# A one-core MoE kernel whose opening is reordered: first-layer weights, pathway gathers, and the first layer of group 0

## The chip, the cores and the metric

One core of a Trainium2 chip. The core has five engines that each run their own instruction list: TensorE (PE, with weight loads as PEld), VectorE (DVE), ScalarE (ACT), GpSimd (POOL) and SyncE (SP); semaphores order them, and 16 DMA engines move data. The metric is the device time of one execution in microseconds; the result is stated as a median of several runs.

## The reference, cut to what matters

Two sequences of 1024 tokens (2048 tokens, 256 features). A conditioning part makes six views of each token and mixes them in a two-layer network; a top-2 mixture of 8 experts follows and is added to the input.

```python
h = _ln(x, pw_g[pathway_ids], pw_b[pathway_ids])
h = _ln(h, cp_g[compartment_ids], cp_b[compartment_ids])
t = _ln(x, tm_g[time_steps], tm_b[time_steps])
m = x + _mlp_ln(memory_state, ...)[:, None, :]
n = x + _mlp_ln(noise_state, ...)[:, None, :]
r = x + _mlp_ln(resource_state, ...)[:, None, :]
s = _ln(x, ms_g[scale_type], ms_b[scale_type])
w = jax.nn.softmax(aw)
cat = jnp.concatenate([w[0] * h, w[1] * t, w[2] * m, w[3] * n, w[4] * r, w[5] * s], axis=-1)
return _mlp_ln(cat, int_W1, int_b1, int_W2, int_b2, int_g, int_be)
...
x = x + _L0_ffn_ref(_L0_cond_ref(...), ...)   # router, top-2, silu(gate) * up, down
```

## The kernel before, in words

The 2048 tokens are 16 tiles of 128, taken two at a time as 8 groups (`groups`: 0 and 1 written out, 2 to 5 in a loop, 6 and 7 written out). For a group VectorE and GpSimd normalise x (`norm_x`, `rstd_c_and_x`), VectorE applies the pathway rows that GpSimd has gathered (`pathway`, L924), ScalarE normalises again (`norm_h`), TensorE turns both results by transposes (`flip_tokens`, `flip_pathway`), ScalarE copies them out (`turned_x`, `turned_h`), TensorE picks the small gains by a one-hot matmul (`gains_of`), VectorE multiplies (`gained`, L961), and the three products are split into a high half (ScalarE, `input_high`, L696) and a low half (GpSimd, `input_low`, L488). `first_layer` (L1263) multiplies them with the first-layer weights w1, also split in halves, adds the plain-x term (`w1x`) and a table of constant terms, and `second_layer` follows. Routing and the expert slots come after the last group, from about 150 us on; this part is outside the change.

The opening, before group 0, makes what all groups share. Six blocks of w1 are scaled by the softmax weights (`mix`): five by ScalarE (L668), one by VectorE. ScalarE rounds three of them to 16 bits (L673) and GpSimd makes their low parts (L538). VectorE sums three blocks to `w1x` (L875, L876). A side network of three small two-layer nets on the batch's states runs over PE, ScalarE, VectorE (`side_norm`, `side_columns` with L852 to L854) and GpSimd (the power `side_rs`), and is written into the bias rows (`side_bias`). `table` (L1229) multiplies all bias rows with w1, and VectorE splits the result in three parts (L1027 to L1031). The gains are split into three parts by ScalarE (L650, L662) and VectorE (`gain_parts` L881, `gain_low` L885).

Every engine works through its list in order, so the order is written by hand. SP's list starts with 19 loads; the last of them is issued at L355. After it stands a loop that waits for each group's gathers and passes them on; VectorE waits for what SP passes on.

```python
for g in range(NG):
    sp.wait_ge(pw_dma[g], 16 * GT)
    sp.sem_inc(pw_ready, 1)
```

In the same loop, at g equal to 1, SP issues the loads of the first expert's weights (L366); ScalarE first needs them in group 1. GpSimd issues the gathers (`gather_pw`, L414), one for each tile: four at the start, the others between its own steps. On PE, `keep_warm` (L1223) issues matmuls whose results nobody reads; 12 of them stand in the opening.

## Time and profile before

| | us |
|---|---|
| median of 3 runs | 497.18 (497.08 to 497.61) |
| the profiled execution, its own time | 496.34 |
| its span | 494.6 |
| busy: PE / DVE / ACT / POOL | 427.9 / 283.0 / 215.0 / 238.5 |
| first layer of group 0 starts on PE | 45.60 |
| group 1 starts on PE | 61.22 |

The span is the time from the first to the last instruction of the profiled execution. Engines run beside each other, so busy times don't add up to it. A timeline lists an engine's instructions in order, equal neighbours merged; the bracket behind a row is the time for which the engine stood idle before it, and what ended that.

### The profile page before, as it was taken

To read this page: it belongs to the slowest core of one execution; us is meant where nothing else is said; L and a number is where in the kernel's file an instruction comes from. 1 tells how busy PE (TensorE), PEld (TensorE's weight loads), DVE (VectorE), ACT (ScalarE), POOL (GpSimd) and SP (SyncE) were. 2 spreads that over 40 slices of the span, in tenths; PEclk is the share of its full clock that TensorE was granted. 3 is DMA by queue.
4 is the path that set the end of the run, shared out by engine and by line. 5 is a ranking of instruction groups with operands and counts; after the bars stand their busy time and mean duration, and the time that the engine had idled before them with its cause. 6 is when DMAs were issued, how large, how long until landed. Compare 5 with 4: busy or idle time off the path is not lost.

```text
span 494.6 us, 15150 instructions
## 1 busy us (share of the span) xinstructions
PE 427.9 (87%) x5204; PEld 382.6 (77%) x5205; DVE 283.0 (57%) x582; ACT 215.0 (43%) x361; POOL 238.5 (48%) x276
## 2 busy tenths in 40 slices
PE   2537897989898898999999999997799998999980
PEld 2225675767775488999999999996799997999970
DVE  2179898989745845555555555555255557233320
ACT  2171354645555014545454545454245555333320
POOL 5356787776775457575143423241242344334221
PEclk9959898989999899999999999999799999999995
DMA  7994244110002253554554244424415422212110
GB/s 227 318 378 168 85 144 165 43 31 29 20 27 61 112 192 95 202 163 129 159 148 136 35 137 139 140 38 136 139 23 150 130 35 28 24 23 21 21 23 11
DMA packets 17836, 52.98 MB, mean 107 GB/s; under 512 B 2838, under 2 KB 11414, under 8 KB 15484
## 3 DMA queue, kind: packets, MB, share of 16 engines
q1 hardware_dynamic: 9564, 38.49, 22.6%
q0 software_dynamic: 8240, 14.03, 14.4%
q8 instruction: 24, 0.39, 0.4%
q14 instruction: 8, 0.07, 0.0%
HBM read 45.83 MB, written 8.91 MB: 111 GB/s over the span
## 4 chain that ended last, share of the span: by engine, by line
PE 59%; issue 2%; DVE 1%; DMA 1%; ACT 0%; POOL 0%; POOLq 0%; DVEq 0%; ACTq 0%
PE bank L1411 38%; PE bank L1421 17%; PE bank L1398 2%; PE bank L1389 1%; DVE area_h L1181 1%; DMA out<-area_n,idx_end 1%; PE bank L1223 1%; PE bank L1384 1%; DVE area_h L1186 0%; POOL out L619 0%; ACT area_h L779 0%; ACT area_h L773 0%; ACT area_n L788 0%; DVE scatter_i L1170 0%; DVE slot_gate L1173 0%
## 5 line engine op out<-in xcount | busy, mean ns | idle before, releaser
L1411 PE MATMUL bank<-area_h,w_hi 128*128 128x128 f16 x2240 | 193.6, 220 | 9.0 <-issue 4.6
L1411 PEld LDWEIGHTS bank<-area_h,w_hi 128*128 128x128 f16 x2240 | 152.7, 99 | 11.8 <-DVE area_h L1181 5.1
L1411 PE MATMUL bank<-area_h,w_lo 128*128 128x128 f16 x1120 | 155.1, 220 | 0.0
L1421 PE MATMUL bank<-w_hi,area_h 128*128 128x256 f16 x560 | 103.2, 273 | 0.6 <-DVE area_h L1186 0.6
L779 ACT ACTIVATE area_h<-area_h 128x512 f16<-128x512 f32 x70 | 44.1, 630 | 122.1 <-DVE area_h L1181 108.1
L1411 PEld LDWEIGHTS bank<-area_h,w_lo 128*128 128x128 f16 x1120 | 86.9, 99 | 0.0
L1000 DVE SCALAR_TENSOR_TENSOR w_lo<-staged,w_hi (+1 forms) x64 | 60.8, 986 | 41.7 <-ACT w_hi L677 41.6
L1421 PE MATMUL bank<-w_lo,area_h 128*128 128x256 f16 x280 | 76.4, 273 | 0.0
L606 POOL DMA_INDIRECT out<-area_n,idx_now x33 | 57.8, 1750 | 27.1 <-POOL area_n L600 27.1
L598 POOL COPY idx_now<-scatter_i 128x1 int32 (+1 forms) x33 | 9.5, 289 | 114.1 <-DMA out<-area_n,idx_now 114.1
L1186 DVE TENSOR_TENSOR area_h<-area_h 128x512 f16<-128x512 f32 x70 | 48.1, 688 | 25.2 <-ACT area_h L779 25.2
L677 ACT ACTIVATE w_hi<-staged (+1 forms) x64 | 53.0, 842 | 18.2 <-issue 18.2
L1421 PEld LDWEIGHTS bank<-w_hi,area_h 128*128 128x128 f16 x560 | 54.9, 98 | 6.6 <-DVE area_h L1186 0.9
L1181 DVE SCALAR_TENSOR_TENSOR area_h<-bank,area_h 128x512 f32<-128x512 f32 x70 | 47.9, 684 | 17.1 <-PE bank L1411 14.6
L773 ACT ACTIVATE area_h<-bank 128x512 f32<-128x512 f32 x70 | 40.8, 583 | 34.8 <-PE bank L1411 34.8
L586 POOL DMA_INDIRECT area_x<-c_rows,gather_i x40 | 41.8, 1044 | 25.3 <-issue 13.9
L1078 DVE COPY area_h<-bank 128x512 f16<-128x512 f16 x36 | 15.2, 423 | 63.1 <-PE bank L1398 63.1
L1278 PE MATMUL bank<-w_hi 128*128 128x256 f16 (+1 forms) x192 | 34.9, 280 | 11.0 <-POOL w_hi L488 9.7
L420 POOL TENSOR_TENSOR rstd<-var_eps,neg_half 128x2 f32<-128x2 f32 (+1 forms) x19 | 17.6, 924 | 37.2 <-DVE neg_mean L950 29.8
L488 POOL TENSOR_TENSOR w_hi<-w_hi 128x512 f16<-128x512 f32 (+1 forms) x24 | 30.5, 1289 | 4.4 <-ACT w_hi L696 4.4
L1278 PEld LDWEIGHTS bank<-w_hi 128*128 128x128 f16 x192 | 19.0, 100 | 17.7 <-issue 9.4
L1252 PE MATMUL bank<-ident,area_n 128*128 128x128 f32 x96 | 15.8, 290 | 19.2 <-ACT area_n L630 14.6
(197 smaller groups left out, 571.0 us busy)
## 6 DMA issues: line engine op xcount, KB each, us to landing
staged<-in_moe_w SPq DMA_DIRECT2D x16, 1536.0 KB, 7.1
c_rows<-w_lo SPq DMA_DIRECT2D x8, 256.0 KB, 2.2
w_lo<-in_int_w SPq DMA_DIRECT2D x1, 1536.0 KB, 14.8
area_h<-in_x SPq DMA_DIRECT2D x1, 1536.0 KB, 22.1
area_x<-in_x_cols SPq DMA_DIRECT2D x5, 256.0 KB, 2.7
w_hi<-in_mlp_w SPq DMA_DIRECT2D x1, 768.0 KB
w_hi<-in_id_rows SPq DMA_DIRECT2D x1, 768.0 KB, 18.6
area_x<-in_x_cols SPq DMA_DIRECT2D x1, 768.0 KB, 23.6
```

The lines of the kernel that those rows point to most:

```text
L488: pool.tensor_tensor(in_lo[:, ds(g & 1, 1), cut].rearrange("p a k n -> p (a k) n"), inputs[:, cut], in_hi[:, ds(g & 1, 1), cut].rearrange( ...
L586: pool.indirect_dma_start(slot_x[:, s, :], None, c_dram, bass.IndirectOffsetOnAxis(ap=gather_i[:, s:s + 1], axis=0))\
L606: pool.indirect_dma_start(out, bass.IndirectOffsetOnAxis(ap=idx_now[:], axis=0), y_now, None, compute_op=ALU.add).then_inc(scattered, 16)
L677: act.activation(w_hi[:, ds((q & (NBUF * NPC - 1)) * PW, PW)], staged[:, ds((q & (NPC - 1)) * PW, PW)], ACT.Copy, scale=W_SCALE).then_inc( ...
L773: act.activation(silu_g[:, h, :], ps_gate[h][:, :], ACT.Silu, scale=1.0 / W_SCALE).then_inc(silu_done, 1)
L779: act.activation(h_hi[:, h * HF:(h + 1) * HF, :], hidden[:, h, :].rearrange("p (c n) -> p c n", c=HF), ACT.Copy).then_inc(h_hi_done, 1)
L1000: v.scalar_tensor_tensor(w_lo[:, at], staged[:, ds((q & (NPC - 1)) * PW, PW)], W_SCALE, w_hi[:, at], ALU.mult, ALU.subtract).then_inc(lo_s ...
L1181: v.scalar_tensor_tensor(hidden[:, h, :], ps_up[h][:, :], H_SCALE / W_SCALE, silu_g[:, h, :], ALU.mult, ALU.mult).then_inc(hidden_done, 1)
L1186: v.tensor_tensor(h_lo[:, h * HF:(h + 1) * HF, :], hidden[:, h, :].rearrange("p (c n) -> p c n", c=HF), h_hi[:, h * HF:(h + 1) * HF, :], A ...
L1278: mm(ps_mid[:, f], w[:, n, k, cut], part, start=(n + k + i == 0), stop=False)
L1411: last = mm(ps[:, f * P:(f + 1) * P], part[:, col:col + P], rows[:, xp * KC + k, :], start=(i == 0), stop=(i == 3 * KC - 1))
L1421: last = mm(y, hid[:, f, :], w[:, at:at + D], start=(f + i == 0), stop=(f == FC - 1 and i == 2))
```

## The change

It touches the opening and group 0 only. The DMA list of SP is reordered: group 0's x comes earlier, the one-hot ids are loaded in two parts, and w1 leaves SP's list. ScalarE issues w1's loads itself, in three parts, at the start of its list, loads the silu table early, and scales all six blocks of w1 before it treats the side network. The low parts of w1 go from GpSimd to VectorE, the sum `w1x` from VectorE to GpSimd. GpSimd issues two gathers at the start instead of four and the others at later places. VectorE waits on the gathers' own semaphores for groups 0 to 3. In VectorE's list the gained inputs of group 0, `norm_x(1)` and `pathway(1)` move ahead of the side bias, and the x variance of group 2 moves ahead of the table. On PE, group 0 no longer calls `first_layer` for one half of the outputs after the other: `opening_layer` runs both halves together, in two banks, part by part, with the router bias, the side transposes, the table, the gains and the x transposes of group 1 in between. The three parts of `keep_warm` in the opening, 4 matmuls each, become one of 2.

The diff, cut to its core:

```diff
-        ps_side_y = bank[5][0:SB, 0:D]
+        mid_first = ps_mid[:, 0], bank[3][:, GW:2 * GW]
+        flip_second = bank[7][:, :].rearrange("p (k n) -> p k n", k=KC)
+        ps_side_y = bank[7][0:SB, 2 * P:2 * P + D]
...
 @block.sync
+            sp.dma_start(x_sb[:, 0:GT], x_tiles[:, 0:GT]).then_inc(x0_in, 16)
             for dst, src in ((state_sb, state_t), (side_w1, mlp_w1), (cols, mlp_cols)):
                 sp.dma_start(dst[:], src).then_inc(side_in, 16)
-            sp.dma_start(x_sb[:, 0:GT], x_tiles[:, 0:GT]).then_inc(x0_in, 16)
             sp.dma_start(gain_f, gains).then_inc(gains_in, 16)
+            sp.dma_start(codes[:, :], row_codes).then_inc(hot_in, 16)
+            sp.dma_start(id_sb[:, first], id_rows[:, first]).then_inc(hot_in, 16)
...
-            sp.dma_start(w1, int_w1).then_inc(w1_in, 16)
             sp.dma_start(bias_sb[:, 0:3, :, :], bias_t).then_inc(bias_in, 16)
-            for dst, src in ((codes[:, :], row_codes), (id_sb, id_rows)):
-                sp.dma_start(dst, src).then_inc(hot_in, 16)
+            sp.dma_start(x_tr[:, 0:1], x_groups[:, 0:1]).then_inc(x_tr_dma[0], 16)
...
+            sp.dma_start(id_sb[:, later], id_rows[:, later]).then_inc(hot2_in, 16)
...
 @block.gpsimd
             gather_pw(range(0, GT))
             pool.memset(neg_half[:], -0.5).then_inc(exponent_ready, 1)
-            gather_pw(range(GT, 2 * GT))
-            pool.wait_ge(exponent_ready, 1)
-            rstd_c_and_x(-1, 0, 1)
...
             const(pool.iota(trash_i[:], pattern=[[1, 1]], base=T + 1, channel_multiplier=1))
+            pool.wait_ge(exponent_ready, 1)
+            rstd_c_and_x(-1, 0, 1)
...
             pool.tensor_copy(ident16[:], ident[:]).then_inc(consts_ready, 1)
+            gather_pw(range(2, 5))
...
-            gather_pw([4])
             rstd_h(0)
-            gather_pw(range(5, 7))
-            rstd_c_and_x(-1, 1, 3)
+            pool.wait_ge(w1_scaled, 6)
+            pool.tensor_tensor(w1x, w1[:, 2], w1[:, 3], ALU.add).then_inc(w1_summed, 1)
+            pool.wait_ge(w1_summed, 1)
+            pool.tensor_tensor(w1x, w1x, w1[:, 4], ALU.add).then_inc(w1_ready, 1)
+            gather_pw([5])
+            input_low(0, 0)
+            input_low(0, 1)
             pool.wait_ge(side_var, 1)
             pool.tensor_tensor(side_rs[:], side_ve[:], neg_half[0:SB, 0:1], ALU.pow).then_inc(side_rstd, 1)
-            gather_pw([7])
-            for i, block_i in enumerate((1, 5, 0)):
-                pool.wait_ge(w1_high, i + 1)
-                pool.tensor_tensor(w1_lo[:, i], w1[:, block_i], w1_hi[:, i], ALU.subtract).then_inc(w1_low, 1)
-            gather_pw([8])
-            for n in range(3):
-                input_low(0, n)
+            rstd_c_and_x(-1, 1, 3)
+            input_low(0, 2)
...
-            gather_pw(range(9, 11))
+            gather_pw([6, 7])
             rstd_h(1)
-            gather_pw([11])
+            gather_pw([8])
+            rstd_c_and_x(-1, 2, 5)
+            gather_pw([9, 10, 11])
             groups(pool, group)
...
 @block.scalar
+            act.dma_start(w1[:, 0:2], int_w1[:, 0:2]).then_inc(w1_in, 16)
+            act.dma_start(w1[:, 5:6], int_w1[:, 5:6]).then_inc(w1_in, 16)
+            act.dma_start(w1[:, 2:5], int_w1[:, 2:5]).then_inc(w1_late_in, 16)
+            def scale_w1(i):
+                act.activation(w1[:, i], w1[:, i], ACT.Copy, scale=mix[:, 14 + i:15 + i]).then_inc(w1_scaled, 1)
             act.wait_ge(mix_diff, 1)
             act.activation(mix[:, 6:12], mix[:, 0:6], ACT.Exp).then_inc(mix_exp, 1)
+            act.wait_ge(mix_exp, 1)
+            act.activation(silu_first[:], mix[:, 6:7], ACT.Silu)
+            act.wait_ge(mix_ready, 1)
+            act.wait_ge(w1_in, 16 * 2)
+            for i in (1, 5, 0):
+                scale_w1(i)
+            for n, block_n in enumerate((1, 5, 0)):
+                act.wait_ge(w1_scaled, n + 1)
+                act.activation(w1_hi[:, n], w1[:, block_n], ACT.Copy).then_inc(w1_high, 1)
             act.wait_ge(gains_in, 16)
             act.activation(gains3, gain_f, ACT.Copy).then_inc(gain_part, 1)
+            act.wait_ge(w1_late_in, 16)
+            for i in (2, 3, 4):
+                scale_w1(i)
+            act.wait_ge(gain_rest, 1)
+            for q in (2, 1):
+                act.activation(gains3[32 * q:32 * q + 32], gain_f[32 * q:32 * q + 32], ACT.Copy).then_inc(gain_part, 1)
...
             norm_h(0)
-            act.wait_ge(mix_ready, 1)
-            act.wait_ge(w1_in, 16)
-            for i in (1, 5, 0, 2, 3):
-                act.activation(w1[:, i], w1[:, i], ACT.Copy, scale=mix[:, 14 + i:15 + i]).then_inc(w1_scaled, 1)
...
             input_high(0, 0, 2)
+            turned_h(0)
             input_high(0, 2, 3)
-            turned_x(1)
             norm_h(1)
+            turned_x(1, flip_second)
             groups(act, group)
...
 @block.vector
             def side_bias():
...
+                chain(v.tensor_tensor(router_b, router_b, ps_router_b, ALU.add))
...
-            def w1_sums():
...
+            def w1_low_parts():
+                for i, block_i in enumerate((1, 5, 0)):
+                    dve.wait_ge(w1_high, i + 1)
+                    v.tensor_tensor(w1_lo[:, i], w1[:, block_i], w1_hi[:, i], ALU.subtract).then_inc(w1_low, 1)
...
             def pathway(g, ranked=-1):
...
-                dve.wait_ge(pw_ready, g + 1)
+                if isinstance(g, int) and g < 4:
+                    dve.wait_ge(pw_dma[g], 16 * GT)
+                else:
+                    dve.wait_ge(pw_ready, g + 1)
...
             pathway(0)
+            dve.wait_ge(hot_in, 32)
+            hot_columns(slice(0, 2 * GW))
             gain_low()
+            w1_low_parts()
+            gained(0, 0)
+            gained(0, 1)
             dve.wait_ge(x1_in, 16)
             variance_x_c(1, -1)
             side_norm()
-            w1_rest_scaled()
+            gained(0, 2)
             side_columns()
-            hot_columns(slice(0, 2 * GW))
+            norm_x(1)
+            pathway(1)
             side_bias()
-            for n in range(3):
-                gained(0, n)
-            w1_sums()
-            norm_x(1)
+            dve.wait_ge(hot2_in, 16)
+            hot_columns(slice(2 * GW, T))
+            dve.wait_ge(x_in, 16)
+            variance_x_c(2, -1)
             dve.wait_ge(table_done, 1)
...
 @block.tensor
+            def opening_layer():
+                pe.wait_ge(xturn_ready, 1)
+                for n in range(2):
+                    pe.wait_ge(in_lo_ready, n + 1)
+                    for f in range(KC):
+                        input_part(0, mid_first[f], f, n)
+                pe.wait_ge(x_tr_dma[0], 16)
+                pe.wait_ge(w1_ready, 1)
+                x_part(0, mid_first[0], 0)
+                router_bias()
+                side_flip()
+                x_part(0, mid_first[1], 1)
+                pe.wait_ge(bias_in, 16)
+                table(range(0, 3), True, False)
+                pe.wait_ge(w1_scaled, 6)
+                pe.wait_ge(bias_ready, 1)
+                table(range(3, 6), False, True).then_inc(table_done, 1)
+                gains_of(1)
+                flip_tokens(1, flip_second)
+                pe.wait_ge(in_lo_ready, 3)
+                for f in range(KC):
+                    input_part(0, mid_first[f], f, 2)
+                pe.wait_ge(table_ready, 2)
+                for f in range(KC):
+                    table_part(0, mid_first[f], f)
...
             flip_tokens(0)
-            keep_warm(4)
+            keep_warm(2)
+            pe.wait_ge(hot_ready, 1)
+            pe.wait_ge(gain_part, 3)
+            pe.wait_ge(gains_low, 1)
+            gains_of(0)
             pe.wait_ge(side_silu, 3 * KC)
...
-            keep_warm(4)
             flip_pathway(0)
-            keep_warm(4)
-            pe.wait_ge(bias_in, 16)
-            pe.wait_ge(w1_scaled, 3)
-            table(range(0, 3), True, False)
-            side_flip()
...
-            pe.wait_ge(w1_ready, 1)
-            pe.wait_ge(w1_low, 3)
             groups(pe, group)
```

## Rows read from the trace of the kernel before

**Rows 1.** Stretches, busy us (count) PE, PEld, DVE, ACT, POOL; PEclk, DMA share, GB/s
```profile
0.00:25.88 25.88, 9.43 (x36) 5.29 (x37) 4.52 (x15) 4.88 (x11) 10.40 (x30) 0.95 0.91 271
...
25.88:45.60 19.72, 10.62 (x44) 7.31 (x44) 16.61 (x32) 10.47 (x16) 12.43 (x13) 0.71 0.87 327
...
180.00:494.60 314.60, 290.86 (x4342) 279.62 (x4340) 155.32 (x238) 139.32 (x231) 120.36 (x137) 0.97 0.36 94
```

**Rows 2.** SP's timeline: start us, duration us, engine, line, operation, destination<-source
```profile
10.21 15.50 SPq L355 DMA_DIRECT2D area_x<-in_x_cols  x1
...
27.49 0.82 SPq L366 DMA_DIRECT2D staged<-in_moe_w  x2
```

**Rows 3.** VectorE's timeline; in brackets idle time before, and its releaser
```profile
12.14 1.14 DVE L921 TENSOR_SCALAR area_n<-area_h,mean_var,rstd 128x256 f32<-128x256 f32 x2 [0.92 <-POOL rstd L420]
...
13.20 1.20 DVE L881 TENSOR_TENSOR w_lo<-w_lo 96x1024 f32<-96x1024 f32 x1
...
25.88 0.69 DVE L931 TENSOR_TENSOR area_n<-area_n,area_x 128x512 f32<-128x512 f32 x1 [11.48 <-SPq L359]
...
28.72 0.16 DVE L950 TENSOR_SCALAR neg_mean<-mean_var 128x2 f32<-128x2 f32 x1
...
30.16 0.75 DVE L891 BATCH_NORM_STATS2 stats<-area_h 128x6 f32<-128x256 f32 x2
...
32.53 0.14 DVE L847 TENSOR_SCALAR side_ve<-side_mv 6x1 f32<-6x1 f32 x1
...
35.26 4.37 DVE L853 TENSOR_TENSOR w_lo<-w_lo 6x256 f32<-6x256 f32 x1
...
39.66 0.41 DVE L854 TENSOR_TENSOR w_lo<-w_lo 6x256 f32<-6x256 f32 x1
...
47.80 0.41 DVE L1027 CAST table<-bank 96x256 bf16<-96x256 f32 x1
...
49.52 0.42 DVE L1031 TENSOR_TENSOR table<-w_lo,table 32x256 bf16<-32x256 f32 x1
...
55.28 1.28 DVE L961 TENSOR_TENSOR w_hi<-area_n,bank 128x512 f32<-128x512 f32 x2
```

**Rows 4.** ScalarE's timeline, 11 to 59 us
```profile
11.32 1.06 ACT L650 ACTIVATE w_lo<-w_lo 96x1024 bf16<-96x1024 f32 x1 [6.46 <-DMA w_lo<-in_gains]
...
32.03 1.93 ACT L668 ACTIVATE w_lo<-w_lo,mix 128x512 f32<-128x512 f32 x3
...
55.97 0.81 ACT L709 ACTIVATE w_lo<-bank,cols 128x256 f32<-128x256 f32 x2
...
57.30 1.68 ACT L696 ACTIVATE w_hi<-w_hi 128x1024 f16<-128x1024 f32 x2
```

**Rows 5.** GpSimd's timeline, 4 to 63 us
```profile
4.16 0.97 POOL L414 DMA_INDIRECT area_x<-in_pw_table,pw_idx  x1 [0.30 <-issue]
...
35.96 3.38 POOL L538 TENSOR_TENSOR w_lo<-w_lo,w_hi 128x512 f16<-128x512 f32 x3
...
58.44 4.27 POOL L488 TENSOR_TENSOR w_hi<-w_hi 128x512 f16<-128x512 f32 x3 [0.34 <-ACT w_hi L696]
```

**Rows 6.** TensorE's timeline, 34 to 44 us
```profile
34.79 3.95 PE L1229 MATMUL bank<-w_lo,w_hi 128*96 128x256 f32 x12
...
41.19 2.75 PE L1229 MATMUL bank<-w_lo,w_hi 128*96 128x256 f32 x12
```

**Rows 7.** DMA issues: count, KB each, median us from issue to landing
```profile
area_x<-in_pw_table,pw_idx POOLq DMA_INDIRECT x1, 9.6
...
area_h<-in_x SPq DMA_DIRECT2D x1, 1536.0 KB, 22.1
...
staged<-in_moe_w SPq DMA_DIRECT2D x2, 1536.0 KB, 13.0
```

**Rows 8.** Line L414: ns of an issue (min/median/max), then us to landing
```profile
L414 POOL DMA_INDIRECT area_x<-in_pw_table,pw_idx x16: 946/1022/1184, 2.7 to 68.5; - x16
...
DMA to landing us min/median/max: 3.2/5.5/11.9
```

More of the change, by code:

```diff
@@ L102, in moe_program @@
         mix = sb("mix", [P, 20], F32)
+        silu_first = sb("silu_first", [P, 1], F32)
         area_x = sb("area_x", [P, NS * D], F32)
@@ L504, in group @@
             def group(g):
-                rstd_c_and_x(g - 1, g + 2, g * 2 + 5 if not isinstance(g, int) or g < NG - 1 else g * 2 + 4)
                 opening = isinstance(g, int) and g == 0
+                if not opening:
+                    rstd_c_and_x(g - 1, g + 2, g * 2 + 5 if not isinstance(g, int) or g < NG - 1 else g * 2 + 4)
                 if opening:
@@ L727, in group @@
                     turned_x(g + 1)
+                if opening:
+                    silu(g)
                 if isinstance(g, int) and g == 1:
@@ L734, in group @@
                     norm_c(g - 1)
-                if opening:
-                    silu(g)
                 if has(g + 1):
@@ L1031, in _ @@
             v.tensor_tensor(table3[64:96], table_f[64:96], table3[64:96], ALU.subtract).then_inc(table_ready, 1)
-            dve.wait_ge(router_b_done, 1)
-            chain(v.tensor_tensor(router_b, router_b, ps_router_b, ALU.add))
-            pathway(1)
-            hot_columns(slice(2 * GW, T))
-            dve.wait_ge(x_in, 16)
             dve.sem_inc(topk_step, 6)
             def group(g):
-                variance_x_c(g + 2, g - 1)
+                opening = isinstance(g, int) and g == 0
+                if not opening:
+                    variance_x_c(g + 2, g - 1)
                 if has(g - 2):
@@ L1237, in side_flip, with router_bias @@
                 last.then_inc(side_t_done, 1)
+            def router_bias():
+                pe.wait_ge(w2_in, 32)
+                pe.wait_ge(side_var, 1)
+                for k in range(KC):
+                    mm(ps_router_b, cols[:, 10 + k:11 + k].to_broadcast([P, P]), router_sb[:, k, :],
+                       start=(k == 0), stop=(k == KC - 1))
             def gains_of(g):
@@ L1261, in flip_pathway, with x_part, input_part, table_part @@
                 flip(flip_h, h1, hflip_done)
+            def x_part(g, mid, f):
+                for k in range(KC):
+                    mm(mid, w1x[:, k, f * P:(f + 1) * P],
+                       x_tr[:, ds(g & (NXT - 1), 1), k * GW:(k + 1) * GW].rearrange("p a n -> p (a n)"),
+                       start=False, stop=False)
+            def input_part(g, mid, f, n):
+                for k in range(KC):
+                    hi, lo = (part[:, ds(g & 1, 1), n * KC + k].rearrange("p a n -> p (a n)") for part in (in_hi, in_lo))
+                    for i, (w, part) in enumerate(((w1_hi, hi), (w1_hi, lo), (w1_lo, hi))):
+                        mm(mid, w[:, n, k, f * P:(f + 1) * P], part, start=(n + k + i == 0), stop=False)
+            def table_part(g, mid, f):
+                mm(mid, table3[:, f * P:(f + 1) * P], onehot[:, ds(g * GW, GW)], start=False, stop=True)\
+                    .then_inc(mid_done, 1)
             def first_layer(g, f):
-                cut = slice(f * P, (f + 1) * P)
                 for n in range(3):
@@ L1312, in group @@
                     flip_tokens(g + 1)
-                first_layer(g, 0)
                 if opening:
-                    gains_of(1)
-                    flip_tokens(g + 1)
-                if has(g + 1) and not opening:
+                    opening_layer()
+                else:
+                    first_layer(g, 0)
+                if has(g + 1):
                     flip_pathway(g + 1)
-                first_layer(g, 1)
-                if opening:
-                    flip_pathway(g + 1)
+                if not opening:
+                    first_layer(g, 1)
                 if has(g - 1):
@@ L1341, in _ @@
             last.then_inc(side_y_done, 1)
-            keep_warm(4)
             flip_pathway(0)
-            keep_warm(4)
-            pe.wait_ge(bias_in, 16)
-            pe.wait_ge(w1_scaled, 3)
-            table(range(0, 3), True, False)
-            side_flip()
-            pe.wait_ge(hot_ready, 1)
-            pe.wait_ge(gain_part, 3)
-            pe.wait_ge(gains_low, 1)
-            gains_of(0)
-            pe.wait_ge(w1_scaled, 5)
-            pe.wait_ge(w1_rest, 1)
-            pe.wait_ge(bias_ready, 1)
-            table(range(3, 6), False, True).then_inc(table_done, 1)
-            pe.wait_ge(w2_in, 32)
-            for k in range(KC):
-                last = mm(ps_router_b, cols[:, 10 + k:11 + k].to_broadcast([P, P]), router_sb[:, k, :],
-                          start=(k == 0), stop=(k == KC - 1))
-            last.then_inc(router_b_done, 1)
-            pe.wait_ge(w1_ready, 1)
-            pe.wait_ge(w1_low, 3)
             groups(pe, group)
```

60 lines of the change are left out of this document (19 added, 41 removed).

## Prediction

> **What bounds the kernel now.** I read the stages first [rows 1]. After 180 us TensorE is busy for 290.86 of 314.6 us, and nothing there is touched. The first 45.6 us look different: TensorE is busy for 9.43 of the first 25.88 us and 10.62 of the next 19.72, while the DMA engines are busy for 91% and 87%. So the opening is bound by arrivals and by waits, and the question is which wait ends last. The DMA queue's own timeline [rows 2] answers it: the issue at L355, the last of the input loads, occupies SP from 10.21 to 25.71. SP's list is strictly in order, and behind that issue stands the loop that passes the gathers on (wait for `pw_dma[0]`, increment `pw_ready`). VectorE's timeline [rows 3] shows the victim: `pathway(0)` at L931 starts at 25.88 after 11.48 us idle, released by SP's L359. The data was there long before: the second gather was issued at 4.16 [rows 5] and took 9.6 us [rows 7], so it landed at 13.8. From 25.88 on, one chain of VectorE, GpSimd, ScalarE and TensorE steps leads to group 1. I take as the mark the first low half that GpSimd makes for group 1, L488 at 58.44 [rows 5]: from there both kernels run the same group loop, and what the opening wins or loses is read there.
>
> **Where pathway(0) goes: time A.** It waits on the gathers directly now, but stands behind `gain_parts`, which needs ScalarE's copy of the gains. In ScalarE's list that copy now stands behind six operations of the first w1 blocks. The gains land at 11.32 [rows 4]. Ahead of or beside them now move up to 1.57 MB of w1, issued by ScalarE (w1 was behind the gains before); at the 271 GB/s of the first stretch [rows 1] that is at most 5.8 us. So the gains land between 11.3 and 17.1; I take the middle, 14.2, because two queues now fill at once. The three scalings of the first blocks take 1.93 [rows 4] and the three roundings as long by the same row, so the first half of w1 has to be in by 10.4 to stay hidden; at 271 GB/s it needs 2.9 us alone. Then the copy, 1.06 [rows 4], and `gain_parts`, 1.20 [rows 3]: A = 14.2 + 2.3 = 16.5, bounds 13.6 and 19.4. The gather's own landing, 13.8, moves by at most the same 5.8 to 19.6; it has fewer tiles beside it, and I leave it hidden.
>
> **From A to the mark**, in order:
> 1. `pathway(0)` costs 3.0 (25.88 to 28.88, first and last row [rows 3]); `hot_columns`, moved ahead, about 0.5 (0.69 for a wider operation of its kind, L931); `gain_low` 1.2, as L881. A + 4.7.
> 2. `w1_low_parts` moves from GpSimd to VectorE, `w1x` from VectorE to GpSimd, so both run two-input operations side by side. Alone VectorE's three cost 0.69 each. But L853, 6x256, took 4.37 beside GpSimd's L538 (three in 3.38), where its twin L854 took 0.41 [rows 3, 5]. So I let GpSimd's two, 1.13 each, come in between: 4.3 instead of 2.1. A + 9.0. ScalarE's last scalings and gain copies run beside this and hide under it; if they ran late, the wait would show at `gain_low`.
> 3. `gained(0,0)` and `(0,1)`: 1.28 as in L961 [rows 3]. A + 10.3. TensorE's `gains_of(0)` and side matmuls lie beside steps 2 and 3.
> 4. Two branches. VectorE: x variance and `side_norm`, 2.5 (30.16 to 32.67, [rows 3]), `gained(0,2)` 0.64: A + 13.4. GpSimd: ScalarE's wider rounding 1.1 [rows 4], then two `input_low` at 1.42 (a third of 4.27, [rows 5]), and only then the side power, 0.6 by estimate: A + 14.8. GpSimd ends last.
> 5. `side_columns`: three operations of 0.41 by L854, 1.3 with their gaps, when alone; before, the last two ran from 35.26 to 40.07 because of L853 [rows 3]. I take 1.3 plus one GpSimd operation of 1.42: A + 17.5; bounds 16.1 and 20.0.
> 6. `norm_x(1)` 1.14 and `pathway(1)` 3.0, which now stand ahead of `side_bias` (four small operations, 0.16 each by L950): A + 22.3. The issues of gathers 2, 3 and 4 are moved behind GpSimd's constants, some 5 us later; with the worst landing of 11.9 [rows 8] they would still be in by 25, against a need at A + 18.6 = 35.
> 7. Second half of the table on TensorE. L1229 took 2.75 in one place and 3.95 in another, soon after TensorE had been idle [rows 6]; the granted clock averages 0.71 of full speed between 25.88 and 45.6, so part of that stretch was at the lower level, 1.2 GHz [rows 1]. `keep_warm` shrinks from 12 to 2, but there is more work beside it; I take 2.75. A + 25.1. VectorE's x variance for group 2 and second `hot_columns` hide under this; they wait for `x_in`, landed 22.1 us after an issue just ahead of L355, so by 32 [rows 2, 7], against A + 22.3 = 38.8. That cover is 6 us.
> 8. Table copies 2.1 (47.80 to 49.94, [rows 3]): A + 27.2. The last matmuls of layer one, some 0.3 by estimate, run behind: the interleaving in two banks puts the rest of layer one ahead of this wait, where it costs nothing. ScalarE's silu and `turned_h` take 1.3 (55.97 to 57.30), the wider rounding 1.1 (two thirds of 1.68, [rows 4]): A + 30.0. `gained(1,·)` (1.28) ends before that.
>
> So the mark falls at 16.5 + 30.0 = 46.5 instead of 58.44: 11.9 us earlier. GpSimd's gathers 6 to 11, some 1.0 to 1.2 each [rows 8], lie in its waits; the last three end about when the rounding does, with no cover to spare. The MoE weights: SP issues the two halves at 27.49, 13.0 us to landing [rows 2, 7], so they are in by about 41, ahead of group 1's split even at 46.5. Some 5 us of cover remain, and the total of bytes is unchanged.
>
> **The sum.** The profiled execution took 496.34 us (span 494.6 and 1.74 around it); minus 11.9 is 484.4. The median of the runs, 497.18, stands 0.84 above that execution: 485.3.
>
> **Range.** Best: gains at 11.3 (2.9 less), no lock in steps 2 and 5 (3.6 less): 478.8. Worst: A at 19.6 (3.1 more), side columns as before (2.6), cold table (1.2): 492.2. I take 479.5 to 491.
>
> **Rivals.**
> - *The gathers pay for w1* (0.20). If the three issuing engines share evenly, pathway(0) waits for its gather until 19.6: 488.4. For: the DMA share is already 91% [rows 1]. Against: only two tiles stand in the queue instead of four. The Trainium skill, "DMA: Bandwidth & Descriptors", section "Issuing engines are not separate DMA queues", states that DMAs issued by several engines run on the same 16 DMA engines and interleave, so a further issuer saves issue time only; by that rule this rival holds. The trace of before has no load on ScalarE's queue to test it on.
> - *The gathers hold GpSimd* (0.05). Five of them now stand ahead of the mark in GpSimd's list while VectorE works. If each were held as L853 was, 4.0 us over its twin for three GpSimd operations, so 1.3 each [rows 3, 5], that is 6.6 us: 491.9. Against: all 16 issues took 0.95 to 1.18 [rows 8], also those beside a busy VectorE. The Trainium skill, "SBUF — State Buffer", section "SBUF: two separate sides", warns that a GpSimd-issued DMA can be starved of descriptors by VectorE; by that rule this rival holds, and the issue times here do not show it.
> - *ScalarE is caught as SP was* (0.06), the slower one. Its list begins with three DMA issues. If the third is held until the queues drain, as L355 was until 25.71 [rows 2], the exponential, w1 and the gains all follow: 25.7 + about 1.3 for the mix weights + 3.9 + 2.3 = 33.2 for A, the mark at 63.2, and 502 us. It turns to a loss once ScalarE comes free later than 21. Against: L355 was the 19th issue on its queue, and this is the third.
> - *It does not do what it says* (0.04): the wait that ends last is elsewhere, say in the landing of the weights for group 1, and less than 2 us stays: about 496.
>
> **How the numbers follow.** Forecast 0.65; the remaining chances as given. The likeliest time is the forecast's; the range takes in the first rival and the bounds. A difference of about 0.2%, 1 us, is what a measurement of this kernel can tell from none. Faster collects the forecast and the first two rivals and half of the last: 0.92; same 0.02; slower 0.06.
>
> **What would show it.** Right: no idle time of VectorE released by SP before L931's successor, pathway(0) between 13.6 and 19.6, the first `input_low` of group 1 near 46.5, and the distance from there to the end unchanged. Step 2 or 5 is wrong if no VectorE operation there is longer than 1 us. It is wrong as a whole if ScalarE's first scaling starts after 20, or if ScalarE waits on `stage_ready` in group 1.

## The result and the profile after

The changed kernel takes 494.44 us in the median (487.57 to 496.49, nine runs), the kernel before 497.75 beside it. The ratio is 0.9876, 95% interval 0.9829 to 0.9923; it is taken over the fast executions alone (of the nine, four lay more than 1.5% above the fastest and are left out), so it is not the quotient of the medians. Forecast was 485.3, within 479.5 to 491: the sign is right, the size is not. Some 9 us of the expected gain are missing from the end. They are not missing from the opening.

The page of the changed kernel: span, the engines' shares of the chain that ended last, the costliest group, and the instruction queue.

```profile
span 492.7 us, 15132 instructions
...
q8 instruction: 25, 0.41, 0.3%
...
PE 57%; issue 4%; DVE 2%; ACT 1%; DMA 1%; ACTq 1%; POOL 0%; DVEq 0%; POOLq 0%
...
L1453 PE MATMUL bank<-area_h,w_hi 128*128 128x128 f16 x2240 | 197.3, 223 | 15.7 <-issue 14.4
```

"issue" is time in which an engine waited for nothing that the profile shows. It has 4% of the chain here; in the kernel before it had 2%, and the same group (its L1411) showed 9.0 us of idle time, 4.6 of it "issue". That is the first hint of where the gain went. First, though, the opening, by stretches (columns as in [rows 1]) up to the first pathway product and from there to the mark:

```profile
0.00:15.80 15.80, 3.45 (x16) 3.42 (x18) 4.27 (x15) 8.61 (x15) 9.20 (x30) 1.00 0.90 296
15.80:45.63 29.83, 22.63 (x125) 15.22 (x123) 25.97 (x60) 11.94 (x24) 20.67 (x23) 1.00 0.91 317
```

TensorE is now busy for 22.63 of the 29.83 us to the mark, at the full granted clock. SP's timeline, to be read beside [rows 2]:

```profile
9.82 11.20 SPq L361 DMA_DIRECT2D area_x<-in_x_cols  x1
21.30 2.77 SPq L372 DMA_DIRECT2D staged<-in_moe_w  x2
```

SP is still held by its last load, for 11.2 us instead of 15.5. But VectorE no longer stands behind that. Its timeline, which answers to [rows 3]:

```profile
14.66 1.22 DVE L896 TENSOR_TENSOR w_lo<-w_lo 96x1024 f32<-96x1024 f32 x1 [2.68 <-ACT w_lo L676]
15.80 0.68 DVE L949 TENSOR_TENSOR area_n<-area_n,area_x 128x512 f32<-128x512 f32 x1
...
20.46 4.07 DVE L891 TENSOR_TENSOR w_lo<-w_lo,w_hi 128x512 f16<-128x512 f32 x3
24.45 1.27 DVE L979 TENSOR_TENSOR w_hi<-area_n,bank 128x512 f32<-128x512 f32 x2
...
29.74 1.92 DVE L873 TENSOR_SCALAR w_lo<-w_lo,side_mv,side_rs 6x256 f32<-6x256 f32 x1 [1.00 <-POOL side_rs L545]
31.70 0.41 DVE L874 TENSOR_TENSOR w_lo<-w_lo 6x256 f32<-6x256 f32 x1
...
33.46 0.69 DVE L949 TENSOR_TENSOR area_n<-area_n,area_x 128x512 f32<-128x512 f32 x1
...
40.31 0.42 DVE L1050 CAST table<-bank 96x256 bf16<-96x256 f32 x1 [0.61 <-PE bank L1249]
...
41.85 0.41 DVE L1054 TENSOR_TENSOR table<-w_lo,table 32x256 bf16<-32x256 f32 x1
```

The first pathway product starts at 15.80 instead of 25.88, and VectorE's longest wait from there to the mark is the 1.00 us at 29.74. ScalarE's timeline ([rows 4]) has its three new DMA issues, 0.42 to 0.46 us each, and the copy of the gains:

```profile
0.80 0.42 ACTq L654 DMA_DIRECT2D w_lo<-in_int_w  x1
...
1.72 0.45 ACTq L656 DMA_DIRECT2D w_lo<-in_int_w  x1
...
13.57 1.06 ACT L676 ACTIVATE w_lo<-w_lo 96x1024 bf16<-96x1024 f32 x1 [1.99 <-DMA w_lo<-in_gains]
```

GpSimd's timeline ([rows 5]) has the longest gather issue, the low halves of group 0 with the side power behind them, and the mark:

```profile
15.17 1.53 POOL L420 DMA_INDIRECT area_x<-in_pw_table,pw_idx  x1 [0.30 <-issue]
...
26.91 2.26 POOL L494 TENSOR_TENSOR w_hi<-w_hi 128x512 f16<-128x512 f32 x2 [2.07 <-ACT w_hi L715]
29.13 0.58 POOL L545 TENSOR_TENSOR side_rs<-side_ve,neg_half 6x1 f32<-6x1 f32 x1
...
45.63 3.93 POOL L494 TENSOR_TENSOR w_hi<-w_hi 128x512 f16<-128x512 f32 x3
```

The mark stands at 45.63 instead of 58.44, 12.8 us earlier; 46.5 was forecast. So the lead is lost behind it. To find the place, both kernels are cut at the same points of their work. An expert slot is one tile of up to 128 tokens of one expert; VectorE's `product` (L1201, L1181 before), which multiplies gate and up, runs 70 times, twice for each of 35 slots. The first stretch goes from product 0 to 37, the next to 41, then to 55, and the last to the end. The changed kernel:

```profile
172.30:324.00 151.70, 150.37 (x2283) 145.33 (x2281) 88.33 (x135) 77.56 (x127) 67.39 (x73) 1.00 0.45 125
324.00:355.04 31.04, 19.79 (x251) 18.74 (x249) 9.67 (x16) 8.97 (x14) 9.07 (x12) 0.84 0.38 109
355.04:413.39 58.35, 57.76 (x872) 55.55 (x869) 34.96 (x52) 31.50 (x51) 20.79 (x28) 1.00 0.33 75
413.39:492.70 79.31, 62.10 (x892) 59.18 (x892) 22.44 (x38) 21.19 (x38) 18.98 (x24) 0.91 0.15 17
```

The kernel before, the same four:

```profile
183.01:334.67 151.66, 150.36 (x2283) 145.32 (x2281) 88.31 (x135) 77.33 (x127) 67.27 (x71) 1.00 0.44 126
334.67:359.83 25.16, 19.32 (x251) 18.21 (x249) 9.58 (x15) 8.84 (x14) 6.50 (x9) 0.86 0.42 128
359.83:418.09 58.26, 57.76 (x872) 55.58 (x869) 34.94 (x52) 31.37 (x51) 21.90 (x28) 1.00 0.33 75
418.09:494.60 76.51, 60.41 (x892) 57.62 (x892) 22.43 (x38) 21.18 (x38) 23.88 (x30) 0.93 0.19 21
```

The second column is a stretch's length: the first and the third agree to 0.1 us, the second is 5.9 us longer after the change, the fourth 2.8. Ahead of product 0 the lead had already shrunk from 12.8 to 10.7 (183.01 less 172.30). TensorE's waits in the expert slots (310 to 460 us) of the changed kernel, line, releaser, total, times, longest:

```profile
PE bank L1453 <- issue: 14.4, 3, 7.0
```

and of the kernel before:

```profile
PE bank L1411 <- issue: 4.6, 1, 4.6
PE bank L1411 <- DVE area_h L1181: 3.1, 2, 1.8
```

The two waits put down to L1181 are 1.23 and 1.84 us long and stand at 336.24 and 419.43, in the same two slots as the first and the third pause of the changed kernel. TensorE's timeline of the changed kernel at its three pauses:

```profile
324.06 0.27 PE L1463 MATMUL bank<-w_hi,area_h 128*128 128x256 f16 x1
328.60 0.61 PE L1453 MATMUL bank<-area_h,w_hi 128*128 128x128 f16 x4 [4.27 <-issue]
...
331.74 0.39 PE L1453 MATMUL bank<-area_h,w_hi 128*128 128x128 f16 x4
...
345.42 0.61 PE L1453 MATMUL bank<-area_h,w_hi 128*128 128x128 f16 x4 [6.99 <-issue]
...
415.95 0.40 PE L1453 MATMUL bank<-area_h,w_hi 128*128 128x128 f16 x4 [3.16 <-issue]
```

Each of these pauses is paid twice: for some 3 us behind it (behind the third from 1 us after its end on) four matmuls take 0.61 to 0.63 instead of 0.39 us. The granted clock of the second stretch averages 0.84, so part of it was at the lower level, 1.2 GHz; ahead of that part TensorE had stood idle. The three places are slot 19, slot 20 and slot 28. Worked out from the reference, the experts fill 5, 10, 3, 1, 3, 5, 1 and 7 slots. So slot 19 is the first of the fifth expert and slot 28 the first of the eighth, each behind an expert that fills one slot and whose inner loop is jumped over; slot 20 follows TensorE's jump back to the head of its outer loop (`for four`, four experts in a pass).

**Theory:** TensorE waits for its own program there. The change leaves out 10 warming matmuls, each a weight load and a matmul, and adds one wait: in the compiled programs everything of TensorE from the end of the opening on stands 19 instructions earlier. **Rivals:** the slots come 13 us earlier and their fetches meet other transfers (timing); or such pauses differ from one execution to the next (chance).

### The profile page after: what moved, and what is told of

Read it like the earlier page. It is cut to its first block, busy times and chain, and to the rows that moved or that the text cites. A ratio compares the mean times of both kernels' runs of the same rounds, so it can differ in the third digit from the quotient of the medians.

```text
span 492.7 us, 15132 instructions
## 1 busy us (share of the span) xinstructions
PE 427.8 (87%) x5194; PEld 384.0 (78%) x5195; DVE 279.9 (57%) x582; ACT 216.3 (44%) x363; POOL 235.1 (48%) x275
## 3 DMA queue, kind: packets, MB, share of 16 engines
q1 hardware_dynamic: 9532, 36.92, 21.5%
## 4 chain that ended last, share of the span: by engine, by line
PE 57%; issue 4%; DVE 2%; ACT 1%; DMA 1%; ACTq 1%; POOL 0%; DVEq 0%; POOLq 0%
PE bank L1453 37%; PE bank L1463 16%; PE bank L1440 2%; DVE area_h L1201 1%; PE bank L1431 1%; PE bank L1243 1%; DMA out<-area_n,idx_end 1%; DVE area_h L1206 1%; PE bank L1426 1%; ACT w_hi L696 0%; POOL out L627 0%; ACT area_h L794 0%; ACTq L696 0%; ACT area_n L809 0%; ACTq L311 0%
## 5 line engine op out<-in xcount | busy, mean ns | idle before, releaser
L1453 PE MATMUL bank<-area_h,w_hi 128*128 128x128 f16 x2240 | 197.3, 223 | 15.7 <-issue 14.4
L1453 PEld LDWEIGHTS bank<-area_h,w_hi 128*128 128x128 f16 x2240 | 155.3, 100 | 18.7 <-issue 15.5
L1453 PE MATMUL bank<-area_h,w_lo 128*128 128x128 f16 x1120 | 156.8, 222 | 0.0
L1453 PEld LDWEIGHTS bank<-area_h,w_lo 128*128 128x128 f16 x1120 | 88.1, 100 | 0.0
L1018 DVE SCALAR_TENSOR_TENSOR w_lo<-staged,w_hi (+1 forms) x64 | 60.9, 988 | 44.0 <-ACT w_hi L696 44.0
L614 POOL DMA_INDIRECT out<-area_n,idx_now x33 | 56.5, 1711 | 27.1 <-POOL area_n L608 27.1
L1201 DVE SCALAR_TENSOR_TENSOR area_h<-bank,area_h 128x512 f32<-128x512 f32 x70 | 48.0, 686 | 26.7 <-PE bank L1453 26.7
L594 POOL DMA_INDIRECT area_x<-c_rows,gather_i x40 | 40.2, 1004 | 25.3 <-issue 13.9
L1300 PEld LDWEIGHTS bank<-w_hi 128*128 128x128 f16 x192 | 19.0, 101 | 18.5 <-issue 11.2
L494 POOL TENSOR_TENSOR w_hi<-w_hi 128x512 f16<-128x512 f32 (+1 forms) x24 | 29.8, 1256 | 2.9 <-ACT w_hi L715 2.8
L1463 PEld LDWEIGHTS bank<-w_lo,area_h 128*128 128x128 f16 x280 | 27.4, 98 | 2.4
L426 POOL TENSOR_TENSOR rstd<-var_eps,neg_half 128x2 f32<-128x2 f32 (+1 forms) x19 | 16.5, 869 | 25.8 <-DVE neg_mean L968 18.9
```

The lines of the kernel that those rows point to most:

```text
L494: pool.tensor_tensor(in_lo[:, ds(g & 1, 1), cut].rearrange("p a k n -> p (a k) n"), inputs[:, cut], in_hi[:, ds(g & 1, 1), cut].rearrange( ...
L594: pool.indirect_dma_start(slot_x[:, s, :], None, c_dram, bass.IndirectOffsetOnAxis(ap=gather_i[:, s:s + 1], axis=0))\
L614: pool.indirect_dma_start(out, bass.IndirectOffsetOnAxis(ap=idx_now[:], axis=0), y_now, None, compute_op=ALU.add).then_inc(scattered, 16)
L1018: v.scalar_tensor_tensor(w_lo[:, at], staged[:, ds((q & (NPC - 1)) * PW, PW)], W_SCALE, w_hi[:, at], ALU.mult, ALU.subtract).then_inc(lo_s ...
L1201: v.scalar_tensor_tensor(hidden[:, h, :], ps_up[h][:, :], H_SCALE / W_SCALE, silu_g[:, h, :], ALU.mult, ALU.mult).then_inc(hidden_done, 1)
L1300: mm(mid, w[:, n, k, f * P:(f + 1) * P], part, start=(n + k + i == 0), stop=False)
```

## Experiments

Line numbers shift by a few between the variants. Where a variant's work between two points is compared, the points are the products named above.

**1. The changed kernel again**, as the yardstick for 2 to 4, which ran beside it. No edit.

> The changed kernel once more, unaltered, as the yardstick for the runs beside it. Both theories expect a ratio to the kernel before of 0.98 to 0.995 (487 to 495 us) and the lead of about 13 us at the start of the token slots (L1426 near 155). They differ in what is late after that. Code theory (TensorE waits for its own program, because every instruction from the end of the opening on stands 19 places earlier in it): the same three pauses ahead of L1453 that end on "issue", near 329, 345 and 416 us, 3 to 7 us each, some 14 us in sum. Chance theory (such pauses fall where a fetch happens to be slow in that execution): their places and lengths differ from the first profile, the sum anywhere from 4 to 14 us.

493.47 us, ratio 0.9916 (0.9882 to 0.9951). The pauses stand at the same three slots, 5.55, 6.63 and 3.03 us long. That is against chance as to where they fall; their lengths differ. The trace puts the first of them down to VectorE's split of an expert's weights (L1018), which ended 0.4 us ahead of its end. TensorE does not wait for that split: in experiment 2 the same slot starts at 326.02, before the split begins at 327.82.

**2. The program pushed back by 19 instructions.**

```diff
+        pe_pad = sem("pe_pad")
...
 @block.tensor
+            for _ in range(19):
+                pe.sem_inc(pe_pad, 1)
             pe.wait_ge(side_in, 16 * 3)
```

> The changed kernel with 19 semaphore increments put ahead of TensorE's first wait, in time in which it stands idle for the side network's weights; every later instruction of TensorE then stands where it stands in the kernel before, and no work is changed. Code theory: the pauses ahead of L1453 fall back to the one of some 4.6 us of before, the lead of 13 us stays less 2 to 4, about 485 us, ratio 0.972 to 0.982, some 8 to 10 us below the changed kernel beside it. Timing rival (the pauses come with the 13 us earlier arrival of the expert slots, when their fetches meet other transfers) and chance theory: no difference from the changed kernel beside it, pauses of 10 us or more in sum.

484.14 us, ratio 0.9744 (0.9699 to 0.9789); 9.3 us below the yardstick, by 19 instructions in idle time. The mark stands at 45.42, product 0 comes at 172.48 (172.30 in the changed kernel), and the stretches have the lengths of the kernel before, to 0.6 us:

```profile
172.48:324.15 151.67, 150.37 (x2283) 145.33 (x2281) 88.26 (x136) 77.57 (x127) 68.81 (x74) 1.00 0.44 126
324.15:349.34 25.19, 19.14 (x251) 18.09 (x249) 9.58 (x16) 8.87 (x14) 8.60 (x12) 0.86 0.46 133
349.34:407.69 58.35, 57.75 (x872) 55.59 (x869) 35.00 (x52) 31.51 (x51) 23.00 (x28) 1.00 0.33 75
407.69:483.60 75.91, 60.41 (x892) 57.61 (x892) 22.43 (x38) 21.20 (x38) 19.02 (x24) 0.93 0.15 18
```

The timing rival falls: the work comes as early as in the changed kernel, yet the pauses (1.54, 4.51 and 1.35 us) are those of before (1.23, 4.61 and 1.84).

**3. The kernel before, pulled forward by 19 instructions.**

```diff
+            for _ in range(1):
+                pe.sem_inc(pe_pad, 1)
             pe.wait_ge(side_in, 16 * 3)
...
             flip_tokens(0)
-            keep_warm(4)
+            keep_warm(2)
...
-            keep_warm(4)
             flip_pathway(0)
-            keep_warm(4)
```

> The kernel before with 10 of the 12 warming matmuls of its opening left out and one semaphore increment added at TensorE's start, so that TensorE's program from the end of the opening on stands 19 places earlier, as in the changed kernel; nothing else is changed. The warming matmuls lie in idle stretches, so the opening's end moves by under 1 us (a lower clock in the opening could cost as much as 1.5 us). Code theory: the pauses of the changed kernel turn up, 14 us instead of 4.6, and it is 6 to 10 us slower than the kernel before, ratio 1.012 to 1.020. Timing rival and chance theory: within 0.4% of the kernel before.

508.25 us, ratio 1.0239 (1.0188 to 1.0289): 10.5 us slower than the kernel before, with its opening unharmed (mark at 57.68). That is a little more than expected. Its long stretch:

```profile
338.05:371.30 33.25, 21.64 (x251) 20.54 (x249) 9.66 (x15) 8.94 (x14) 11.03 (x15) 0.79 0.39 106
```

It takes 33.25 instead of 25.16 us. From product 0 to the end it is 320.6 us instead of 311.6, 9.0 more, where experiment 2 has 9.3 less than the changed kernel. Both directions agree: the position of TensorE's program is worth some 9 us, against 12.8 for the rebuilt opening. The profiled execution is another 3.4 us behind at product 0 already (186.38 against 183.01); 2.3 of that stand in the stretch that experiment 10 looks at, and its cause is not shown.

**4. One edit of the change alone:** VectorE waits on the gathers' own semaphores, in the kernel before.

```diff
-                dve.wait_ge(pw_ready, g + 1)
+                if isinstance(g, int) and g < 4:
+                    dve.wait_ge(pw_dma[g], 16 * GT)
+                else:
+                    dve.wait_ge(pw_ready, g + 1)
```

> The kernel before with one edit of the change alone: VectorE waits for the first four groups' gathers itself and not for SyncE's word. TensorE's program is byte for byte that of before. By the working of the prediction the first pathway product then starts at the landing of the first gathers, 3 to 4 us earlier than before, but the first layer still waits for the weights scaled late in the opening, so the mark moves by 0 to 3 us and the end with it: 494 to 498 us, ratio 0.993 to 1.001. Code theory: whatever lead there is at the token slots stays to the end. Timing rival: part of it is lost in pauses ahead of the gate and up products.

485.83 us, ratio 0.9781 (0.9734 to 0.9827): a miss of the expectation by 8 us. VectorE's timeline of this variant:

```profile
13.90 0.70 DVE L934 TENSOR_TENSOR area_n<-area_n,area_x 128x512 f32<-128x512 f32 x1 [0.33 <-DMA area_x<-in_pw_table,pw_idx]
```

The pathway starts at 13.90, and the mark moves to 47.10, 11.3 of the 12.8 us. The late weights that the expectation counted on were no cause of their own: in the kernel before, ScalarE's list has `norm_h(0)` ahead of their scaling, and that waits for the pathway. With the pathway they came from 32.0 to 20.1 us. From product 0 to the end this variant takes 311.59 us, as the kernel before does, though product 0 comes 8.9 us earlier (174.11): with TensorE's program in place, an earlier arrival costs nothing there.

**5. No jump back:** experiment 2 with TensorE's outer loop written out twice.

```diff
-            with pe.Fori(0, E // NBUF) as four:
+            for four in range(E // NBUF):
...
-                        with pe.If(four < E // NBUF - 1):
+                        if four < E // NBUF - 1:
```

> The changed kernel with 19 increments at TensorE's start, as before, and TensorE's outer loop over two sets of four experts written out twice, so that its program goes on forward after the fourth expert and never jumps back over the four expert bodies; it grows from 232 to 346 KB and executes the same products. Jump theory (TensorE waits for code when a jump lands in a part of the program that isn't there yet: the jump back to the loop's head, and the forward jumps over the inner loops of the two experts that fill one slot, the fourth and the seventh): the pause of 4.5 us near 339 and the 2 us at the lower clock behind it go, 477 to 480 us, ratio 0.960 to 0.966, and the pauses at the two forward jumps stay or change by up to 3 us. Streaming rival (any passage into a new 16 KB piece of program costs, and more program costs more): the pauses stay or multiply, 484 us or above.

476.76 us, ratio 0.9595 (0.9565 to 0.9625), just below the 477 to 480 that were expected. The stretch in which the jump stood:

```profile
324.99:343.30 18.31, 16.74 (x251) 15.69 (x249) 9.62 (x15) 8.64 (x14) 6.01 (x9) 1.00 0.45 121
```

It takes 18.31 instead of 25.19 us, with the granted clock at full; the pause ahead of slot 20 is 0.31 us, though the program is half as long again. The streaming rival falls: a longer program without the jump waits less. (The `If` at the loop's end goes together with the loop; the two were not parted.)

**6 to 8. Other positions:** as 2, with 83, 147 and 211 increments.

> The changed kernel with 83 increments ahead of TensorE's first wait, a quarter of a 16 KB piece (64 B an instruction by the program's length) further than the 19. Position theory (what counts is where the jumps and their targets stand against the pieces of 16 KB): the places of the pauses stay (first slot of the fifth expert, its second, first slot of the eighth), their lengths change, the sum anywhere from 2 to 15 us and the time 480 to 496 us. Length rival (a program that is at least as long as before's has no more pauses than before's): 484 us, as with 19.

> As with 83, but 147 increments: half a piece further than the 19. Position theory: a time of its own between 480 and 496 us. Length rival: 484 us.

> As with 83, but 211 increments: three quarters of a piece further than the 19, and 45 short of a whole piece from the changed kernel's own place. Position theory: a time of its own between 480 and 496 us, nearest to the changed kernel's 493 if the long pauses reach that far. Length rival: 484 us. Should 211 increments take longer than TensorE's first idle stretch of 11.9 us, the opening starts up to 2 us later in either case.

481.04 us, ratio 0.9681 (0.9654 to 0.9708); 488.67, 0.9833 (0.9803 to 0.9863); 507.96, 1.0225 (1.0195 to 1.0254). The totals, above all the last two, can't be read as they are, since an increment on TensorE's queue is dearer than I took it for. TensorE's first matmul with 83:

```profile
13.53 1.20 PE L1241 MATMUL bank<-state_sb,w_hi 128*128 128x2 f32 x5 [13.53 <-issue]
```

and with 211:

```profile
33.21 0.98 PE L1241 MATMUL bank<-state_sb,w_hi 128*128 128x2 f32 x4 [33.21 <-issue]
```

That is 19.68 us for 128 increments, 154 ns each; with 19 the first matmul starts at 11.95. So the opening itself was late, and the position has to be read from product 0 to the end of the span: 320.4 us with none, 311.1 with 19, 307.9 with 83 (478.97 less 171.02), 311.0 with 147 (487.28 less 176.27), 319.3 with 211 (506.16 less 186.90). Longer programs are found at both ends, so length is not what counts; and 211, which is 45 short of the 256 instructions of a whole 16 KB piece (64 B each by the compiled program's length; 0.41 MB in 25 packets of the instruction queue), is nearly back at the value of none.

The expectation that the places of the pauses stay was wrong, and the miss tells more than the totals. TensorE's first pause in the second stretch, with 83 and with 147:

```profile
327.88 0.33 PE L1456 MATMUL bank<-area_h,w_hi 128*128 128x128 f16 x3 [0.72 <-issue]
```

```profile
333.10 0.40 PE L1456 MATMUL bank<-area_h,w_hi 128*128 128x128 f16 x4 [3.12 <-issue]
```

Slot 19 starts without a pause at 322.95 and 328.14; the pause comes when 61 of its matmuls have run with 83, and 30 with 147. So 64 instructions put ahead bring it 31 matmuls nearer to the slot's start, which with their weight loads are 62 instructions. With 211, another 64, it stands ahead of the slot's first matmul, 4.80 us long. These pauses are tied to a place in the length of the program and not to the work. They also show that passing such a place does wait when it comes soon behind a jump.

**9. Both together:** written out, and 83 increments.

> The two kinds of code wait taken down together: the changed kernel with TensorE's outer loop written out twice and 83 increments at its start. With the loop written out and 19 increments 476.8 us were measured; with 83 increments and the loop kept, the two forward jumps cost 0.8 us (fourth expert) and 1.2 us (seventh) less than with 19, and the first products came 1.5 us earlier. Jump theory, if these add: 473.5 to 475.5 us, ratio 0.952 to 0.957. Rival (the second copy of the experts stands elsewhere, so its forward jump behaves by its own place; nothing adds): 476 to 479 us.

474.97 us, ratio 0.9534 (0.9503 to 0.9564), the fastest of all. TensorE has no wait over 0.7 us left after 176 us. The same stretch:

```profile
323.03:340.10 17.07, 16.74 (x251) 15.82 (x249) 9.49 (x16) 8.53 (x14) 4.61 (x6) 1.00 0.41 114
```

**10. The kernel before, written out alone**, the edit of 5.

> The kernel before with its TensorE outer loop written out twice and nothing else, so that the change can be priced with the backward jump out of both kernels. Jump theory: the pause of 4.6 us at 349 and the lower clock behind it go, 6.5 to 8 us, to 489 to 491 us, ratio 0.984 to 0.987; the changed kernel with the same edit (476.8) is then 12 to 14 us below it, which is the lead of the opening whole. Rival (the written-out loop helps only behind the new opening): within 2 us of the kernel before, 495 to 498 us.

489.87 us, ratio 0.9832 (0.9796 to 0.9868). From product 0 to the end it takes 303.1 us instead of 311.6, 8.5 less. The stretch ahead of product 0, from the matmuls that place the tokens in their slots (L1384 here) to the first slot's gate and up, shows the rest:

```profile
168.91:185.64 16.73, 16.73 (x131) 13.95 (x132) 6.62 (x19) 0.60 (x1) 7.50 (x8) 0.69 0.40 142
```

That is 16.7 us at a granted clock of 0.69, with the opening of before. In the profiled execution of the kernel before the same 131 matmuls took 14.07 at 0.88, in the changed kernel 16.93 at 0.70, in experiments 2, 4 and 9 15.6 to 15.7 at 0.78. So 2.9 us of the changed kernel's lost lead stand here, and experiment 10 has 2.7 of them without the new opening. What sets the clock there stays open. With the jump back out of both and TensorE's program at one position, the change itself is worth the ratio 0.9595 of 5 against 0.9832 here: 2.4%, some 12 us.

**11. One part undone:** experiment 2 with VectorE again waiting for SP's word.

```diff
-                if isinstance(g, int) and g < 4:
-                    dve.wait_ge(pw_dma[g], 16 * GT)
-                else:
-                    dve.wait_ge(pw_ready, g + 1)
+                dve.wait_ge(pw_ready, g + 1)
```

> The changed kernel with 19 increments and one part undone: VectorE waits for SyncE's word on the first four groups' gathers, as in the kernel before. SyncE is held by its issue at L361 from 9.8 to 21.0 us, so the word comes at 21.0 to 21.3 and the first pathway product 5.5 to 6 us later than the 15.6 of the kernel with the direct wait. If the chain of the prediction holds (everything from the first pathway product to the mark waits for it), the end comes 4 to 6 us later: 488 to 490 us, ratio 0.981 to 0.986. Rival (the rest of the rebuilt opening hides that wait, since weights and gains are ready by 20 us and the gained products wait for those): 484 to 486 us.

490.09 us, ratio 0.9833 (0.9793 to 0.9874). VectorE's timeline:

```profile
21.72 0.69 DVE L947 TENSOR_TENSOR area_n<-area_n,area_x 128x512 f32<-128x512 f32 x1 [5.61 <-SPq L366]
```

The pathway starts 6.1 us later than in 2, and the mark, at 51.59, comes 6.2 later: from the pathway to the mark one chain holds, with no slack. Experiments 4 and 11 overlap: the direct wait alone gives 2.2%, the rest alone 1.7%, both 2.6%. Both go at the same wait: of the 6.9 us by which the rest alone moves the mark, 4.2 come from SP's word, which now arrives at 21.7 instead of 25.9.

## Why the prediction was wrong

**The step that failed** is the one on which the sum takes the whole 11.9 us off the end: "the distance from there to the end unchanged". The argument for it was "nothing there is touched", and no operation there is. But TensorE's program there was moved by 19 instructions, and the time of its jumps hangs on where they stand. Measured, the distance from the mark to the end went from 436.2 to 447.1 us, 10.9 more. Of these, 8.8 stand between product 0 and the end (311.6 to 320.4 us); with the position of before (experiment 2) that is 311.1. Another 2.9 stand ahead of product 0, at the lower granted clock of experiment 10; from the mark to the token slots 0.8 were won (a lead of 13.6, 155.37 instead of 168.95). Experiment 2 takes 484.14 us where 485.3 was forecast for the change, and that is in part luck: its lead at the mark is 13.0 instead of 11.9, and 2.5 of it go before product 0 (172.48 against 183.01).

**The steps up to the mark**, by their own clock from A:
- A was 16.5, measured 15.80. The gains were copied at 13.57, 0.6 before the middle that I took; the gathers were not what ended the wait: the second was issued at 5.47 and landed 8.4 later, at 13.9, where it had landed at 13.8 before.
- Step 1: +4.7, measured +4.7 (20.46). Step 2: the three low parts 4.3, measured 4.07 beside GpSimd's two sums, where 2.1 stands for three alone; they end at +8.7 instead of +9.0. Step 3: +10.3, measured +9.9.
- Step 4: GpSimd did end last, at 29.71, +13.9 instead of +14.8. The side power, put at 0.6 without a row, took 0.58. Step 5: one of the side columns was held, as taken, but the first (1.92, then 0.41 twice) and not the second as in the kernel before; +16.8 instead of +17.5.
- Steps 6 to 8: `side_bias` ends at 37.32 (+21.5; 22.3 forecast), the table releases VectorE at 40.31 (+24.5; 25.1), the mark stands at +29.8 (30.0). These eight are each within 1 us. The last has another end than the sum gave it: ScalarE's wide rounding was over at 45.21, and the mark follows GpSimd's last gather issue (44.66 to 45.61), where the prediction had said that there is no cover to spare; that cost 0.4 us.

**The rivals.** ScalarE was not caught: its issues took 0.42 to 0.46 us. Gathers did not hold GpSimd for the 1.3 us apiece of that rival: the last five ahead of the mark took 0.95 to 1.07 us, and of the others two were longer than usual, 1.53 and 1.29 beside a busy VectorE, where the longest of before was 1.18. They did not make the pathway wait either: L949 follows L896 with no idle time, and they were in by 13.9, not at 19.6. By the two rules of the Trainium skill that the prediction names there ("DMA: Bandwidth & Descriptors" and "SBUF — State Buffer") both rivals would have held. In these rows the first effect shows at most in the gains, which were in at 13.57 instead of 11.32, and the second at most in the two longer issues. "It does not do what it says" came nearest in time (496) with the wrong mechanism: the lead was there at the mark, and was given back 110 to 370 us later. No rival named TensorE's own code.

**What the profile of before would have told.** Its chain had 2% "issue", and L1411 4.6 us of it in one place: a jump that already waited. I read TensorE's 290.86 busy of 314.6 us as untouchable, without asking what its idle 23.7 us waited for. The Trainium skill, "Runtime: NRT & Kernel Launch", section "Instruction fetch mechanics", states that code is refilled in blocks of 16 KiB ahead of a sequential program, and that a taken branch to a block that isn't there waits for its fetch. The rows agree. In the stretch of experiment 9 the instruction queue moved

```profile
q8 instruction: 3, 0.05, 1.2%
```

and in the same work of the changed kernel

```profile
q8 instruction: 6, 0.10, 1.5%
```

three more pieces for the same matmuls. The other variants lie in between and beyond: 3 pieces in experiments 5 and 10, 4 in 2 and 4, 5 in the kernel before and 7 in 3, whose stretches take 18, 25, 25 and 33 us. The queue does not tell which engine a piece is for. That the jump ahead of slot 19 waits 1.5 us in experiment 2 and 4 to 6 in the changed kernel, 19 instructions apart, no run here explains; why the changed kernel's runs spread over 9 us stays open too.

## What to carry to other kernels

An edit ahead of a loop moves every later instruction of its engine: before calling the rest unchanged, count how many instructions the edit adds or removes, and look for idle time that ends on "issue" at the jumps behind it. Compare two versions at the same position, or with the jumps written out; otherwise a gain of 12 us and a loss of 9 are read as "hardly any difference". And when an in-order queue only passes a signal on, let the consumer wait on the source: one edit of that kind gave 11.3 of the 12.8 us.

## Not expected of the hardware

- 19 instructions on TensorE's queue, put in or taken out of idle time, changed the time by 9.3 us one way and 10.5 the other (9.3 and 9.0 from the first product to the end).
- The changed kernel's pauses of 4.27 and 6.99 us are each followed by some 3 us at the lower clock: its second stretch took 31.04 us, that of experiment 9 17.07. Idle time is 10.9 of the difference, and 3.1 is TensorE's busy time, 19.79 instead of 16.74 for the same 251 matmuls.
- A semaphore increment on TensorE's queue costs 154 ns.
- A VectorE operation that meets a two-input operation of GpSimd may be held for it: 1.92 us for L873 on 6x256, 0.41 for each of the two operations of that size behind it. Not every one is: L979 at 28.07 took 0.67 us beside GpSimd's L494 (26.91 to 29.17), against 0.64 each for the two at 24.45.
